# Accumulating the scan's output five steps behind instead of four, with gate, product and seeding steps moved to suit

## The chip, the cores and the metric

The kernel runs on one core of a Trainium2 chip. The metric is the device time of one execution in microseconds (us). The kernel before took 415.48, 416.75 and 416.8 us in three runs, median 416.75 us.

## The reference

One perceiver block on x (16 x 64 x 256) with context (16 x 256 x 256), all float32:

- `x + cross_attention(layernorm(x), ctx)`: 16 heads, masked softmax;
- `x + mamba(layernorm(x))` on the result: input projection to xi and z (512 channels each), a causal convolution of 4 taps and SiLU give xc; `delta = softplus(..)`; then for each channel and 16 states

```
h_t = exp(delta_t * A) * h_(t-1) + delta_t * B_t * xc_t
y_t = sum over states of h_t * C_t  + xc_t * D
```

  followed by `y * silu(z)` and the output projection;
- `x + ffn(layernorm(x))`, a gated feed-forward layer with quantized weights and activations.

The change touches the second of the three, the state-space scan, alone.

## The kernel before

Everything is held in on-chip memory; each engine runs its own list of instructions in order, written out by hand, and waits on semaphores that other engines raise. The attention takes the first 190 us or so, the scan the time from 191 us to about 368 us, the feed-forward part the rest (its first pieces are laced into the end of the scan).

The scan is cut into 64 half units, numbered `hu` 0 to 63 (`NHU`). Eight of them, four groups of 128 tokens times two halves of the 16 states, make a block: one group of 128 channels for 512 tokens. There are eight blocks, `i` 0 to 7. A half unit passes through these steps:

1. ScalarE computes the decays `exp(delta * A)` for four half units at a time, in eight instructions (`decay`, L1162; `slot(sl)` issues all eight, `half_slot` four).
2. TensorE computes the inflow into PSUM for two half units at once, `inflow(k, phase)`, L735, with k = hu // 2. It has two phases of eight matmuls; phase 0 waits until scan 2k-2 has ended, since the banks turn round in a ring of three. Scans 2k and 2k+1 need both phases.
3. VectorE scans: `scan(hu)`, L1572, into a ring of four buffers; it waits for the inflow, for its four decays' slot and for step 4 of `hu - 4`.
4. GpSimd multiplies by C: `weigh(hu)`, L1866, into another ring of four; it waits for the scan and for step 5 of `hu - 4`.
5. TensorE adds the eight states' parts into PSUM bank 5: `accumulate(hu)`, L745, eight transposing matmuls, in one go or in two groups of four.

When the eight half units of a block are in, VectorE multiplies bank 5 by the gates (`gate(i)`, L1581), and TensorE may then start the bank afresh with `xc * D` of the next block (`seed(i)`, L704), which waits for that gate.

Between these steps stand others. On VectorE: `convolve` (L1538) after scans 5, 9, 13 and 17; `u_of(i)` (L1593), the product of xc and delta for block i, which for i of 4 or more reads an operand that ScalarE has staged in a spare PSUM bank (`stage_xc`, L1178) behind its softplus (L1138) and the copies of the gates (`copy_gates`, L1066); `add_scan` and `ffn_statistics` (L1620, L1630). On TensorE, one extra task per k, all through one spare bank: input projections of the second half of the tokens (`in_proj`, L594 and L598), `x_proj` (L668), the turning of `u` (`turn_u`, L692, which waits for `u_of`), and pieces of the output projection. On GpSimd, `spread_b` (L1854) and, after weigh 48, 50 and 60, `offset_input` (L1875 to L1884), which waits for `ffn_statistics` on VectorE.

TensorE's order in step k is: inflow phase 0, half an accumulation, inflow phase 1, the other half, then the extra task and a second accumulation. With `LAG_ACC = 4` the two accumulations of step k are those of half units 2k-4 and 2k-3. At k = 5, 9, 13, ... (`block_ends`) the second one stands ahead of the extra task, which completes a block; at k = 6, 10, 14, ... (`next_block`) the seed of the next block follows the inflow. VectorE does `gate(i)` after scan 8(i+1)+2.

Of the kernel before, what the change touches and what calls it, by code (L numbers as in the profile page):

```python
# [33 lines left out]
NC = DI // P  # L34
# [16 lines left out]
NH, GT = 2, TG // P  # L51
HN = DS // NH
HU = 2 * HN * L
NHU = NG * NC * NH * GT
# [2 lines left out]
RING_H, RING_G, RING_X, RING_D = 4, 4, 6, 5  # L57
INFLOW_BANKS = (2, 6, 0)
Y_BANK, SPARE_BANK = 5, 4
LAG_ACC = 4  # L60
NT_ACT = 3


# [42 lines left out]
def build(nc, x, ctx_t, mask, wq, wkv, wproj, bproj, vecs, cons, win, wall, wout, wg, wu, wd, out):  # L106
    with ExitStack() as ctx:
# [362 lines left out]
        def _(pe):  # L470
# [224 lines left out]
            def seed(i, tts):  # L695

                if i == 0:
                    pe.wait_ge(bsb_ready, count(1))
                else:
                    pe.wait_ge(yz_ready, count(i))  # L700
                pe.wait_ge(consts, N_LATE_CONSTS)
                pe.wait_ge(xc_ready, count(i + 1))
                for tt in tts:
                    mm = pe.matmul(bank(Y_BANK)[:, tt * P:(tt + 1) * P],  # L704
                                   xc[:, i % RING_X, tt * P:(tt + 1) * P], diagd[:, i % NC],
                                   start=tt == 0, stop=False, skip_group_check=True)
                if tts[-1] == GT - 1:
                    mm.then_inc(y_seed, 1)
# [31 lines left out]
            def accumulate(hu, ns=range(HN)):  # L740

                e = Half(hu)
                pe.wait_ge(g_ready, count(hu + 1))
                for n in ns:
                    mm = pe.matmul(bank(Y_BANK)[:, e.tt * P:(e.tt + 1) * P], g_sb[:, hu % RING_G, n * P:(n + 1) * P], ident,  # L745
                                   start=False, stop=e.nh == NH - 1 and n == HN - 1, is_transpose=True,
                                   skip_group_check=True)
                if ns[-1] == HN - 1:
                    mm.then_inc(y_acc, 1)
# [87 lines left out]
            project(t7)  # L837
            turn_u(0, 6, (z_sb, 1))
            for k in range(NB):
                next_block, block_ends = k > 2 and k % 4 == 2, k % 4 == 1  # L840
                inflow(k, 0)
                if k == 1:
                    pe.wait_ge(z_late, count(1))
                    seed(0, (0, 1))
                elif k == 2:
                    seed(0, (2, 3))
                elif k > 2 and not next_block:
                    accumulate(2 * k - LAG_ACC, range(0, HN // 2))
                inflow(k, 1)
                if next_block:  # L850
                    seed(k // 4, range(GT))
                if next_block or k == 2:
                    accumulate(2 * k - LAG_ACC)
                elif k > 2:
                    accumulate(2 * k - LAG_ACC, range(HN // 2, HN))
                if k > 2 and block_ends:
                    accumulate(2 * k - LAG_ACC + 1)
                if k == 0:
                    turn_u(1, 1, (masked, NT * 16))
                    in_proj(0, NC + 2, Y_BANK, (bsb_ready, 1))  # L860
                    pe.wait_ge(y1_ready, count(NT))
                    scan_in(t7)
                if k == 1:
                    in_proj(0, NC + 3, SPARE_BANK, (xnt_ready, 2 * NT))
                if k == 2:
                    in_proj(1, 0, SPARE_BANK, (z_sb, NC - 1))
                if k == 3:
                    turn_u(2, SPARE_BANK, (conv_step, convolved(1, 0)))
                if k == 4:
                    in_proj(1, 1, SPARE_BANK, (ut_act, 1))  # L870
                if k == 6:
                    in_proj(1, 2, SPARE_BANK, (conv_step, convolved(1, 1)))
                if k == 7:
                    turn_u(3, SPARE_BANK, (conv_step, convolved(1, 2)))
                if k == 8:
                    in_proj(1, 3, SPARE_BANK, (ut_act, 2))
                if k in (10, 11):
                    x_proj(1, 2 * (k - 10), SPARE_BANK, (conv_step, convolved(1, 3)))
                    x_proj(1, 2 * (k - 10) + 1, SPARE_BANK, (conv_step, convolved(1, 3)))
                if k == 12:  # L880
                    turn_b(1, SPARE_BANK, (bsb_ready, 2))
                if k == 13:
                    in_proj(1, 4, SPARE_BANK, (bt_sb, 2))
                if k == 14:
                    turn_u(4, SPARE_BANK, (z_sb, NC))
                if k == 15:
                    in_proj(1, 5, SPARE_BANK, (ut_act, 3))
                if k == 16:
                    in_proj(1, 6, SPARE_BANK, (z_sb, NC + 1))
                if k == 17:  # L890
                    in_proj(1, 7, SPARE_BANK, (z_sb, NC + 2))
                if k == 18:
                    turn_u(5, SPARE_BANK, (z_sb, 2 * NC - 1))
                if k == 19:
                    turn_gated(0, 0, SPARE_BANK, (ut_act, 4))
                if k == 20:
                    turn_gated(0, 1, SPARE_BANK, (yz_sb, 1))
                if k == 21:
                    turn_u(6, SPARE_BANK, (yz_sb, 2))
                if k == 22:  # L900
                    pe.wait_ge(ut_act, count(5))
                    out_proj_of(0, 0, SPARE_BANK)
                if k == 23:
                    out_proj_of(0, 1, SPARE_BANK)
                if k == 25:
                    turn_u(7, SPARE_BANK, (x2_ready, 2))
                if k == 26:
                    turn_gated(0, 2, SPARE_BANK, (ut_act, 6))
                if k == 27:
                    turn_gated(0, 3, SPARE_BANK, (yz_sb, 3))  # L910
                if k == 28:
                    pe.wait_ge(yz_sb, count(4))
                    out_proj_of(0, 2, SPARE_BANK)
                if k == 29:
                    out_proj_of(0, 3, SPARE_BANK)
                if k == 30:
                    turn_input(0, SPARE_BANK)
                if k == 31:
                    turn_input(1, SPARE_BANK)
                if k >= 2 and not block_ends:  # L920
                    accumulate(2 * k - LAG_ACC + 1)
            accumulate(NHU - 4)
            gates(0)
            up(0)
# [416 lines left out]
        def _(dve):  # L1341
# [233 lines left out]
            def gate(i):  # L1575

                g, c = i // NC, i % NC
                dve.wait_ge(y_acc, count(NH * GT * (i + 1)))
                dve.wait_ge(z_silu, count(g + 1))
                gates = zst[:, g, :, c * P:(c + 1) * P]  # L1580
                dve.tensor_tensor(gates, bank(Y_BANK).rearrange("p (t d) -> p t d", t=GT), gates, ALU.mult  # L1581
                                  ).then_inc(yz_ready, 1)

            def u_of(i):

                g, c = i // NC, i % NC
                dve.wait_ge(delta_ready, count(i + 1))
                dve.wait_ge(xc_ready, count(i + 1))
                dve.wait_ge(ut_ready, count(i - 1))
                if g:  # L1590
                    dve.wait_ge(xc_staged, count(c + 1))
                x_of_block = bank(SPARE_BANK) if g else xc[:, ring_x(g, c)]
                dve.tensor_tensor(u_sb[:, i % 2], x_of_block, delta[:, ring_d(g, c)], ALU.mult  # L1593
                                  ).then_inc(u_ready, 1)

            def copy_late_gate():

                dve.wait_ge(inproj_ready, count(NC + 3))
                dve.tensor_copy(zst[:, 0, 2], bank(Y_BANK)).then_inc(z_late, 1)
# [110 lines left out]
            for hu in range(NHU):  # L1710
                scan(hu)
                if hu == 0:
                    copy_late_gate()
                    u_of(3)
                if hu % (NH * GT) == 2 and hu > NH * GT:
                    gate(hu // (NH * GT) - 1)
                if hu in (5, 9, 13, 17):
                    convolve(1, (5, 9, 13, 17).index(hu))
                if hu in (27, 35, 41, 49):
                    u_of(NC + (27, 35, 41, 49).index(hu))  # L1720
                if hu == 24:
                    copy_b(1, SPARE_BANK)
                if hu == 47:
                    add_scan(0, 0)
                if hu == 59:
                    add_scan(0, 1)
                if hu in (50, 52, 60, 61):
                    ffn_statistics((50, 52, 60, 61).index(hu))
                if hu in (54, 56):
                    input_scale((54, 56).index(hu))  # L1730
# [308 lines left out]
```

## Time and profile before

| | |
|---|---|
| three runs | 415.48, 416.75, 416.8 us |
| the profiled execution | 416.8 us, span 415.0 us |
| mean granted TensorE clock | 0.982 |
| busy: PE, DVE, ACT, POOL | 87%, 85%, 67%, 68% of the span |
| scans (VectorE, L1572) | 64, 142.9 us busy |
| weighing (GpSimd, L1866) | 64, 149.5 us busy |

The profile page lists, for one execution, how busy each engine was over the span from the first to the last instruction. The execution's own time is 1.8 us longer than its span. PE is TensorE, DVE VectorE, ACT ScalarE, POOL GpSimd, and Lnnn is a line of the kernel. A recorded duration is somewhat longer than the distance from one instruction's start to the next one's start on the same engine, since their ends and beginnings overlap.

### The profile page before, as it was taken

Reading aid. Unit: us, or ns where it says so; the run is one execution under the profiler, and the core shown is the slowest. Engines: PE = TensorE matmul, PEld = TensorE weight load, DVE = VectorE, ACT = ScalarE, POOL = GpSimd, SP = SyncE. Lnnn points to the kernel's source line nnn. Section 1 sums busy time; section 2 is a strip of 40 time slices with the busy share of each in tenths; the row PEclk is TensorE's granted clock in tenths of the full one; section 3 lists DMA queues with packets and bytes.
Section 4 is the critical chain, followed back from the end, with each engine's and each line's share of the span. In section 5 each row is a group of like instructions: output and inputs, shape, how many; then the busy total and the mean of one; then the engine's idle time right before and its main releaser. Section 6 shows DMA issues by size and latency. Waiting matters only on the chain.

```text
span 415.0 us, 8645 instructions
## 1 busy us (share of the span) xinstructions
PE 360.3 (87%) x2864; PEld 244.1 (59%) x2868; DVE 350.7 (85%) x727; ACT 276.0 (67%) x592; POOL 280.5 (68%) x329
## 2 busy tenths in 40 slices
PE   4899999989998999886987979999889778789694
PEld 2556767666766765453555656656666556457353
DVE  1558888777989778958999998999999999988785
ACT  1267589758966994489756685959974553265654
POOL 0056465555657472248997789999999699976820
PEclk9999999999999999999998999999999999999979
DMA  6971010010100000019300000375000000000001
GB/s 218 389 310 53 1 52 17 39 51 3 53 1 2 2 3 0 2 35 277 99 2 0 2 0 7 115 184 133 2 0 2 0 2 2 0 2 1 13 27 64
DMA packets 22623, 22.41 MB, mean 54 GB/s; under 512 B 1042, under 2 KB 20242, under 8 KB 22068
## 3 DMA queue, kind: packets, MB, share of 16 engines
q1 hardware_dynamic: 22020, 21.39, 16.6%
q8 instruction: 23, 0.38, 0.4%
q10 hardware_dynamic: 560, 0.48, 0.3%
q14 instruction: 20, 0.16, 0.1%
HBM read 20.75 MB, written 1.12 MB: 53 GB/s over the span
## 4 chain that ended last, share of the span: by engine, by line
PE 31%; DVE 23%; issue 15%; POOL 15%; ACT 13%; DMA 1%; DVEq 0%; POOLq 0%; PEldq 0%; ACTq 0%
POOL both L1866 10%; DVE both L1572 8%; PE ps L531 7%; PE ps L500 4%; PE ps L483 3%; PE ps L745 3%; ACT both L1162 3%; PE ps L735 2%; DVE both L1404 2%; PE ps L518 2%; PE ps L561 2%; ACT both L1002 2%; PE ps L548 2%; DVE xc L1538 1%; PE ps L668 1%
## 5 line engine op out<-in xcount | busy, mean ns | idle before, releaser
L1866 POOL TENSOR_TENSOR both<-both 128x1024 f32<-128x1024 f32 x64 | 149.5, 2370 | 7.7 <-DVE both L1572 7.1
L1572 DVE TENSOR_TENSOR_SCAN both<-both,ps 128x1024 f32<-128x1024 f32 x64 | 142.9, 2272 | 4.3 <-PE ps L735 3.8
L1812 POOL TENSOR_SCALAR both<-both,rden 128x256 f32<-128x256 f32 x128 | 61.6, 496 | 63.0 <-DVE rden L1411 62.9
L1162 ACT ACTIVATE both<-delta,a_neg 128x504 f32<-128x504 f32 x120 | 74.7, 703 | 14.8 <-DVE both L1572 14.7
L745 PE MATMUL ps<-con,both 128*128 128x128 f32 x512 | 72.8, 281 | 7.8 <-POOL both L1866 7.7
L1002 ACT ACTIVATE both<-both,negmax 128x256 f32<-128x256 f32 x128 | 63.3, 499 | 17.7 <-DVE negmax L1404 17.7
L745 PEld LDWEIGHTS ps<-con,both 128*128 128x128 f32 x512 | 57.0, 142 | 30.3 <-issue 16.8
L735 PE MATMUL ps<-both 32*128 32x256 f32 x512 | 46.0, 428 | 13.5 <-DVE both L1572 10.8
L1404 DVE CUSTOM_DVE_ANT_0 both<-ps,both 128x256 f32<-128x256 f32 x128 | 47.0, 418 | 6.7 <-PE ps L483 5.5
L531 PE MATMUL ps<-both 128*128 128x512 f32 x64 | 33.8, 653 | 7.4 <-DMA both<-in_ctx_t 6.0
L500 PE MATMUL ps<-con,both 128*128 128x128 f32 x256 | 38.2, 275 | 0.0
L500 PEld LDWEIGHTS ps<-con,both 128*128 128x128 f32 x256 | 30.6, 141 | 12.7 <-issue 8.0
L735 PEld LDWEIGHTS ps<-both 32*128 32x128 f32 x512 | 20.0, 182 | 29.1 <-DVE both L1572 15.5
L561 PE MATMUL ps<-both 128*128 128x256 f32 x128 | 31.1, 387 | 0.5 <-DVE both L1381 0.5
L1416 DVE COPY both<-ps 128x512 f32<-128x512 f32 x32 | 21.6, 677 | 10.2 <-PE ps L500 10.2
L1008 ACT ACTIVATE both<-ps 128x512 f32<-128x512 f32 x32 | 18.8, 588 | 14.9 <-PE ps L500 14.9
L561 PEld LDWEIGHTS ps<-both 128*128 128x128 f32 x128 | 23.1, 190 | 5.7 <-issue 2.3
L1795 POOL TENSOR_TENSOR vareps<-meanvar,eps 128x1 f32<-128x1 f32 x24 | 6.3, 261 | 27.2 <-DVE meanvar L1358 27.1
L1002 ACT ACTIVATION_READ_ACCUMULATOR both<-both,negmax 128x1 f32 x128 | 24.5, 191 | 0.0
L531 PEld LDWEIGHTS ps<-both 128*128 128x128 f32 x64 | 11.7, 204 | 19.7 <-issue 19.4
L483 PE MATMUL ps<-both 32*128 32x256 f32 x256 | 20.6, 399 | 3.1 <-DVE negmax L1404 2.1
L1538 DVE SCALAR_TENSOR_TENSOR xc<-ps,vec,xc 128x504 f32<-128x504 f32 (+2 forms) x24 | 17.5, 731 | 1.3 <-ACT xc L1094 0.6
(145 smaller groups left out, 604.1 us busy)
## 6 DMA issues: line engine op xcount, KB each, us to landing
both<-bounce SPq DMA_DIRECT2D x16, 512.0 KB, 5.6
both<-in_ctx_t SPq DMA_DIRECT2D x8, 512.0 KB, 3.7
both<-in_wg SPq DMA_DIRECT2D x1, 1024.0 KB, 9.2
both<-in_wu SPq DMA_DIRECT2D x1, 1024.0 KB, 10.9
both<-in_wd SPq DMA_DIRECT2D x1, 1024.0 KB, 12.7
win_sb<-in_win SPq DMA_DIRECT2D x1, 1024.0 KB, 14.5
resid<-in_x SPq DMA_DIRECT2D x1, 896.0 KB, 6.4
both<-in_wkv SPq DMA_DIRECT2D x1, 512.0 KB, 3.7
```

The costliest lines, as they stand in the source:

```text
L483: mm = pe.matmul(score_bank(tile, v)[:, bb * LK:(bb + 1) * LK], q2[rows, tile.par, hf, bb].rearrange("p r q -> p (r q)"), kt_sb[rows, tile ...
L500: tr = pe.transpose(pt_bank(tile, u)[:, (q * 2 + kt) * P:(q * 2 + kt + 1) * P], sm[:, u, q * LK + kt * P:q * LK + (kt + 1) * P], ident)
L531: mm = pe.matmul(kv_bank(tile, hf), wkv_sb[:, k, hf * P:(hf + 1) * P], ctx_sb[:, tile.par, k], start=k == 0, stop=k == KD - 1)
L561: mm = pe.matmul(kv_bank(tile, 1 - bb)[:, kt * D:(kt + 1) * D], ctx_sb[:, tile.par, k, bb * LK + kt * P:bb * LK + (kt + 1) * P], wkv_sb[:, ...
L735: mm = pe.matmul(bank(inflow_bank(hu) + sq).rearrange("p (n h t) -> p n h t", n=HN, h=2)[:, :, th], ut[rows, e.idx % 2, tt], bd[rows, e.nh ...
L745: mm = pe.matmul(bank(Y_BANK)[:, e.tt * P:(e.tt + 1) * P], g_sb[:, hu % RING_G, n * P:(n + 1) * P], ident, start=False, stop=e.nh == NH - ...
L1002: act.activation(s, s, ACT.Exp, scale=-1.0, bias=negmax[:, u, q:q + 1], accum_out=den[:, u, q:q + 1]).then_inc(expd, 1)
L1162: act.activation(da[sl % 2].rearrange("p (a s n t) -> p a s n t", a=GT, n=HN, s=2)[:, :, :, n, 1:L], delta[:, idx % RING_D].rearrange("p ( ...
L1404: dve.tensor_tensor_reduce(sm[:, u, q * LK:(q + 1) * LK], score_bank(tile, u)[:, q * LK:(q + 1) * LK], maskf[:, tile.par, q * LK:(q + 1) * ...
L1572: dve.tensor_tensor_scan(h_sb[:, hu % RING_H], da[e.slot % 2][:, e.tt * HU:(e.tt + 1) * HU], bank(inflow_bank(hu), 2), 0.0, ALU.mult, ALU. ...
L1812: pool.tensor_scalar(s, s, rden[:, u, q:q + 1], 1.0, ALU.mult, ALU.mult).then_inc(normed, 1)
L1866: pool.tensor_tensor(g_sb[:, hu % RING_G].rearrange("p (n s t) -> p s n t", n=HN, s=2), h_sb[:, hu % RING_H].rearrange("p (s n t) -> p s n ...
```

## The change

No instruction is added or removed. `LAG_ACC` becomes 5, so that step k accumulates half units 2k-5 and 2k-4. Every step from k = 3 on, the steps with a new block included, now splits the first accumulation around the second inflow phase, and the second accumulation stands ahead of the extra task, save at k = 6, 10, ..., 30, where the order is: extra task, seed, accumulation. A block is thus completed one step later, and VectorE's `gate(i)` moves from after scan 8(i+1)+2 to after scan 8(i+1)+3. `u_of(3)` moves from after scan 0 to after scan 12, `u_of(4)` from after scan 27 to after scan 26, and `u_of(5)` from after scan 35 to after scan 34. GpSimd's, ScalarE's and the DMA queues' lists stay as they are.

```diff
-LAG_ACC = 4
+LAG_ACC = 5
...
             for k in range(NB):
-                next_block, block_ends = k > 2 and k % 4 == 2, k % 4 == 1
                 inflow(k, 0)
                 if k == 1:
                     pe.wait_ge(z_late, count(1))
                     seed(0, (0, 1))
                 elif k == 2:
                     seed(0, (2, 3))
-                elif k > 2 and not next_block:
+                elif k > 2:
                     accumulate(2 * k - LAG_ACC, range(0, HN // 2))
                 inflow(k, 1)
-                if next_block:
-                    seed(k // 4, range(GT))
-                if next_block or k == 2:
-                    accumulate(2 * k - LAG_ACC)
-                elif k > 2:
+                next_block = k > 2 and k % 4 == 2
+                if k > 2:
                     accumulate(2 * k - LAG_ACC, range(HN // 2, HN))
-                if k > 2 and block_ends:
+                if k >= 2 and not next_block:
                     accumulate(2 * k - LAG_ACC + 1)
...
-                if k >= 2 and not block_ends:
+                if next_block:
+                    seed(k // 4, range(GT))
                     accumulate(2 * k - LAG_ACC + 1)
+            accumulate(NHU - 5)
             accumulate(NHU - 4)
...
                 scan(hu)
                 if hu == 0:
                     copy_late_gate()
+                if hu == 12:
                     u_of(3)
-                if hu % (NH * GT) == 2 and hu > NH * GT:
-                    gate(hu // (NH * GT) - 1)
                 if hu in (5, 9, 13, 17):
                     convolve(1, (5, 9, 13, 17).index(hu))
-                if hu in (27, 35, 41, 49):
-                    u_of(NC + (27, 35, 41, 49).index(hu))
+                if hu in (26, 34, 41, 49):
+                    u_of(NC + (26, 34, 41, 49).index(hu))
+                if hu % (NH * GT) == 3 and hu > NH * GT:
+                    gate(hu // (NH * GT) - 1)
```

## Rows read from the trace of the kernel before

**Rows 1.** Two lines by themselves: ns min/median/max, first and last start in us.
```profile
L1572 DVE TENSOR_TENSOR_SCAN both<-both,ps x64: 2256/2276/2289, 191.4 to 359.1; 128x1024 f32<-128x1024 f32 x64
...
L1866 POOL TENSOR_TENSOR both<-both x64: 2347/2366/2417, 195.3 to 365.0; 128x1024 f32<-128x1024 f32 x64
```

**Rows 2.** Busy time by stage: columns PE, PEld, DVE, ACT, POOL, clock, DMA, GB/s.
```profile
326.40:373.10 46.70, 38.18 (x297) 26.92 (x292) 44.33 (x50) 22.45 (x35) 43.49 (x32) 1.00 0.01 1
```

**Rows 3.** The scan's line: what VectorE waited for ahead of it (us, times).
```profile
  PE ps L735: 3.8, 6
```

**Rows 4.** GpSimd in order of time: start, duration, line, count, idle before and releaser.
```profile
280.87 41.84 POOL L1866 TENSOR_TENSOR both<-both 128x1024 f32<-128x1024 f32 x18
326.45 0.19 POOL L1875 TENSOR_TENSOR f_s<-f_s,eps 128x1 f32<-128x1 f32 x1 [3.74 <-DVE f_s L1633]
```

**Rows 5.** VectorE in order of time, 200 to 232 us.
```profile
201.65 4.46 DVE L1572 TENSOR_TENSOR_SCAN both<-both,ps 128x1024 f32<-128x1024 f32 x2 [0.19 <-PE ps L735]
...
221.28 0.67 DVE L1581 TENSOR_TENSOR zst<-ps,zst 128x512 f32<-128x512 f32 x1
221.86 6.63 DVE L1572 TENSOR_TENSOR_SCAN both<-both,ps 128x1024 f32<-128x1024 f32 x3
229.11 2.27 DVE L1538 SCALAR_TENSOR_TENSOR xc<-ps,vec,xc 128x504 f32<-128x504 f32 x3 [0.62 <-ACT xc L1094]
```

**Rows 6.** TensorE in order of time, 221 to 253 us.
```profile
221.42 1.52 PE L735 MATMUL ps<-both 32*128 32x256 f32 x16 [2.44 <-DVE both L1572]
...
224.66 1.88 PE L745 MATMUL ps<-con,both 128*128 128x128 f32 x8
226.37 1.89 PE L594 MATMUL ps<-xnt,win_sb 128*128 128x512 f32 x4
...
244.53 1.52 PE L735 MATMUL ps<-both 32*128 32x256 f32 x16 [2.44 <-DVE both L1572]
...
249.56 1.04 PE L745 MATMUL ps<-con,both 128*128 128x128 f32 x8
250.53 0.71 PE L735 MATMUL ps<-both 32*128 32x256 f32 x8
...
252.40 0.66 PE L745 MATMUL ps<-con,both 128*128 128x128 f32 x4
```

**Rows 7.** Busy time of one microsecond, columns as in rows 2.
```profile
223.00:224.00 1.00, 1.00 (x5) 1.00 (x6) 1.00 (x1) 0.00 (x0) 0.80 (x1) 0.50 0.00 0
```

**Rows 8.** ScalarE in order of time, 257 to 288 us.
```profile
257.04 4.96 ACT L1162 ACTIVATE both<-delta,a_neg 128x504 f32<-128x504 f32 x8 [1.63 <-DVE both L1572]
...
263.32 2.93 ACT L1138 ACTIVATE delta<-dtb,vec 128x512 f32<-128x512 f32 x4
...
266.82 0.60 ACT L1178 ACTIVATE ps<-xc 128x512 f32<-128x512 f32 x1
...
280.32 4.95 ACT L1162 ACTIVATE both<-delta,a_neg 128x504 f32<-128x504 f32 x8
286.15 0.60 ACT L1066 ACTIVATE zst<-ps 128x512 f32<-128x512 f32 x1 [0.88 <-PE ps L598]
286.84 0.60 ACT L1178 ACTIVATE ps<-xc 128x512 f32<-128x512 f32 x1
```

**Rows 9.** VectorE in order of time, 264 to 300 us.
```profile
264.28 0.67 DVE L1581 TENSOR_TENSOR zst<-ps,zst 128x512 f32<-128x512 f32 x1
...
267.55 0.69 DVE L1593 TENSOR_TENSOR u_sb<-ps,delta 128x512 f32<-128x512 f32 x1 [0.41 <-ACT ps L1178]
...
287.58 0.68 DVE L1593 TENSOR_TENSOR u_sb<-ps,delta 128x512 f32<-128x512 f32 x1
...
297.51 4.46 DVE L1572 TENSOR_TENSOR_SCAN both<-both,ps 128x1024 f32<-128x1024 f32 x2 [0.27 <-issue]
```

**Rows 10.** The SyncE queue in order of time, and that transfer's time to landing.
```profile
258.28 0.34 SPq L444 DMA_DIRECT2D dtb<-bounce  x1
...
dtb<-bounce SPq DMA_DIRECT2D x1, 256.0 KB, 3.2
```

## The prediction

> **What bounds the kernel now.** I read the lines of the scan and the weighing first, then VectorE and GpSimd in order of time, then what the scan's line waited for, and last TensorE and ScalarE around each wait. The 64 scans start between 191.4 and 359.1 us, the weighings between 195.3 and 365.0 [rows 1]; one follows another at 2.19 us (three are recorded as 6.63 us with an overlap of 0.07) [rows 5]. GpSimd runs 18 weighings without a gap from 280.87 to 322.71 us (2.32 us each), then idles 3.74 us until VectorE has the first layer statistics [rows 4], and from 326.4 to 373.1 us it is busy 43.49 of 46.7 us [rows 2]; the remainder lies between adjacent instructions. So there are two regimes. Up to 326.45 us VectorE sets the pace: a microsecond lost on VectorE moves GpSimd's restart by a microsecond. After it GpSimd works off a fixed list, and what VectorE loses there is hidden as long as it stays ahead. VectorE's waits ahead of scans are short, 3.8 us on TensorE in six places [rows 3]. None of them is for GpSimd, although TensorE, which stands between, could pass one on.
>
> The question is therefore when VectorE is through the statistics behind scan 50 (326.45 us, [rows 4]). I carry a delay D along that path; all durations are from the profiled execution of 416.8 us (span 415.0 us and 1.8 us around it), 0.05 us above the median of the runs shown.
>
> **The change part by part.** No work is added, so every cost is one of order.
>
> *Gate 0, later by one scan.* Scan 10 began at 219.08 us, one scan ahead of the gate at 221.28 [rows 5], and TensorE's burst followed it at 221.42 [rows 6]. In the new order TensorE runs inflow, four transposes, inflow, four transposes; such a group took 2.53 us (250.53 to 252.40 + 0.66) [rows 6]. Half unit 7, the last of the block, is thus complete at 221.42 + 2.53 = 223.95 us, and the gate can start just after 224.0. Scans 10 and 11 are over at 219.08 + 4.38 = 223.46: VectorE waits 0.55 us, where before it waited for nothing. Its clock adds to it. TensorE idled 2.44 us ahead of 221.42 [rows 6] and the granted clock was 0.50 at 223 us [rows 7], its lower level, 1.2 GHz; what precedes does not change. Eight transposes then took 1.71 us (224.66 to 226.37) instead of 0.97 (249.56 to 250.53) [rows 6], so four lose 0.37 us and the rest of the inflow some 0.25: 0.6 us more. The bounds are 0 (the clock falls elsewhere) and 0.6; I take 0.6, since it fell here. Gate 0 costs 1.15 us.
>
> *u_of(3) from scan 0 to scan 12.* It gives 0.6 us (u_of(5) at 287.58, next scan at 287.58 + 0.60 [rows 9]) back at the start, but scan 4 already waits for TensorE there (0.19 us at 201.65 [rows 5]) and then waits 0.8. Behind scan 12 nothing hides it: +0.6. Against it the convolution at 229.11 us loses its wait of 0.62 us (0.7 from start to start) [rows 5]: it came from the projection that TensorE began at 226.37 [rows 6], and that now stands ahead of the seed. What is late next is the scans themselves. D = 1.15 + 0.6 - 0.7 = 1.0 us at scan 14.
>
> *k = 10, gate 1.* TensorE needed 6.0 us from one burst to the next (244.53 to 250.53 [rows 6]) for two scans and a gate of VectorE, 4.96 us. The same groups stand there in another order, so again 6.0, and this chain sets scan 22. The gate's new wait of 0.55 us lies beside it and costs nothing. The waits that TensorE's load makes (most of rows 3) stay for the same reason. The x_proj behind k = 11 moves back by one accumulation, 0.97 us; its data reach ScalarE's softplus through a transfer issued at 258.28 that lands 3.2 us later, 261.5 [rows 10], 1.8 us ahead of 263.32 [rows 8]. That cover remains; if it did not, the price would be at most 0.97 us.
>
> *u_of(4) from behind scan 27 to behind scan 26.* This is the largest term. What it reads was staged by ScalarE at 266.82 + 0.60 = 267.42, and it began at 267.55, after 0.41 us of waiting [rows 8, 9]. ScalarE's chain to it (eight decays from 257.04, released by scan 23, then softplus, a copy, the staging [rows 8]) has no other release than scan 23, and is not in the diff; it moves by D alone. Before, VectorE used that time for gate 2 (from 264.28 [rows 9], 0.58) and scan 27 (2.19). In the new order both stand behind the product: VectorE waits from 264.28 + D to 267.55 + D, and then still has 2.19 + 0.58 = 2.8 us to do that it had done before. D = 3.8. Queued behind the wait are scan 27, gate 2 and all scans after; on TensorE turn_u(4), seed 3 and the second accumulation of k = 14. They are done within scan 27 and the gate, so the next inflow is on time.
>
> *u_of(5) from behind scan 35 to behind scan 34.* Before, it began at 287.58 when the staging had ended at 286.84 + 0.60 = 287.44 [rows 8, 9], so scan and staging came together. Scan 34 had ended at 284.8. ScalarE's chain here is a copy behind the projection of k = 16, eight decays (280.32, 4.98 from start to start as at 257.04), a copy (286.15) and the staging [rows 8]. That projection moves back by 0.97 us behind the second accumulation; the chain had 0.88 us of idle [rows 8], so the product starts within 0.1 us of the same time, plus D. Again scan 35 and gate 3 fall behind it: +2.8, D = 6.6.
>
> *After that.* Scan 40 waited for ScalarE's decays by 0.27 us [rows 9] and scan 38 for TensorE by 0.2 (one of the six of [rows 3]); both have slack now, -0.5. Gate 4 again lies beside TensorE's chain: 0. The statistics no longer stand behind gate 5: -0.6. D = 5.5 us when GpSimd resumes.
>
> *The tail.* GpSimd's list is the same from 326.45 us, VectorE begins scan 63 at 359.1 us, 5.9 us before GpSimd begins its weighing [rows 1], and new waits of VectorE at gates 5 and 6 are at most 0.55 us each: hidden. In this stretch the longer lag frees TensorE of waiting for weighings, but no later time hangs on that. The sum is 416.8 + 5.5 = **422.3 us**, 1.3% slower.
>
> **The rivals.**
>
> *Faster: the lag removes TensorE's stalls.* The place is the waits of VectorE on TensorE, 3.8 us [rows 3]. If TensorE came late because it waited in order for a weighing of half unit 2k-4, a lag of 5 would take that away, and if ScalarE also staged early, the time would be 416.8 - 3.8 - 0.6 = 412.4 us. It decides once the freed waits exceed those of the two products. For it: GpSimd has no gap for 42 us [rows 4]. Against: from 244.53 to 250.53 TensorE works through without idling [rows 6], so it is its own load. The Trainium skill (Perfetto Trace Analysis, Optimization Strategy) would have one look for gaps on the most contended engine and make the dependency start sooner, which is what the lag does; by that rule the time falls. I give it 0.06.
>
> *No change: the operands are staged early.* If the staging does not hold the two products, D is 1.0 - 0.5 - 0.6, about 0: 416.8 us. Against: the 0.41 us wait of the first [rows 9]. Chance 0.06.
>
> *One product waits, not both.* ScalarE could catch up by the second, since D gives it time: 416.8 + 2.7 = 419.5 us. Against: its chain hangs on TensorE's projections, which move with D. Chance 0.12.
>
> *The clock falls again.* During the two new waits TensorE stands still for about 2 us behind turn_u, as long as ahead of 221.42, where the clock halved [rows 6, 7]; ahead of 244.53 it idled as long and did not fall far enough to show, for its group is as fast. Each fall costs what eight transposes and an inflow cost more, 0.7 to 1.0 us: 424.1 us with both. The Trainium skill (TensorE: Matmul & The Clock Gate, HAM oscillation) says that a TensorE made to wait between bursts starts the next one throttled, and that half the throttled time is lost. Chance 0.14.
>
> **How the numbers follow.** The forecast has 0.62, by itself from 421.2 (the clock stays up at gate 0, and half a microsecond for the small terms) to 423.2. The two cases below 419 hold 0.12; the lower end lies at 419.3 to take in the single wait, the upper end at 424.4 for the clock. About 0.3%, 1.25 us, is what a measurement of this kernel can tell from no change. Faster by more than that: 0.07. Within it: 0.06. Slower: 0.87, from the forecast, the single wait and the clock.
>
> **What would show it.** In the profile after, u_of(4) and u_of(5) on VectorE stand behind idle times of about 3 us each whose releaser is ScalarE's staging, L1178 of before; the first gate stands behind 0.5 to 1.2 us of TensorE's transposes, and the convolution behind scan 13 has no wait. GpSimd's gap ahead of its first offset is there, and from there to the end the two executions have the same length. The prediction is wrong if the two products have no wait, if VectorE's waits on TensorE shrink by more than 2 us before the statistics, or if the stretch behind the statistics shortens, which would mean that GpSimd's list was not what held it.

## The result

The changed kernel takes 424.87 to 429.02 us in 17 executions, against 415.48 to 416.8 us before; the ratio is 1.0248, 95% interval 1.0215 to 1.0282, some 10 us more. (Four further executions, three near 431.5 us and one of 870.03 us, lie far above the others and are left out of the ratio.) Run again as one of the experiments (e5), it took 425.8 us in the median against 416.35, ratio 1.0251 (1.0225 to 1.0278). The forecast was 422.3 us with a range up to 424.4: the direction was right, and the size was little more than half of what was measured.

The profiled execution took 425.23 us, span 423.4 us, 8.4 us over the span before. First the page's two costliest groups and two views by line (ns of one, then idle time ahead of it by releaser); every line number is lower by one or two on these engines than before:

```profile
L1865 POOL TENSOR_TENSOR both<-both 128x1024 f32<-128x1024 f32 x64 | 149.8, 2362 | 18.6 <-PE ps L745 12.5
L1570 DVE TENSOR_TENSOR_SCAN both<-both,ps 128x1024 f32<-128x1024 f32 x64 | 143.0, 2272 | 5.7 <-PE ps L735 5.7
...
  DVE u_sb L1591: 5.7, 2
...
  PE ps L745: 2.8, 5
```

A scan and a weighing cost what they did [rows 1]. VectorE waits 5.7 us for inflows in nine places (six and 3.8 us before, [rows 3]), 5.7 us in two places for ScalarE's staging (the third line is out of the view of L1176, L1178 of before), and 2.8 us in five places for the last transposes of a block ahead of a gate (the fourth, of L1579). GpSimd now idles 12.5 us for accumulations, which looks like the largest loss and is none: VectorE never waits for GpSimd in the scan, and GpSimd itself still waits for VectorE's statistics at the end of this stretch (2.58 us, below).

VectorE in order of time, the changed kernel (start, duration, line, count, idle before and its releaser):

```profile
219.21 4.45 DVE L1570 TENSOR_TENSOR_SCAN both<-both,ps 128x1024 f32<-128x1024 f32 x2
224.99 0.69 DVE L1579 TENSOR_TENSOR zst<-ps,zst 128x512 f32<-128x512 f32 x1 [1.33 <-PE ps L745]
...
230.57 2.25 DVE L1536 SCALAR_TENSOR_TENSOR xc<-ps,vec,xc 128x504 f32<-128x504 f32 x3
...
242.66 2.27 DVE L1536 SCALAR_TENSOR_TENSOR xc<-ps,vec,xc 128x504 f32<-128x504 f32 x3 [0.84 <-ACT xc L1092]
...
270.15 0.69 DVE L1591 TENSOR_TENSOR u_sb<-ps,delta 128x512 f32<-128x512 f32 x1 [3.13 <-ACT ps L1176]
...
279.25 4.46 DVE L1570 TENSOR_TENSOR_SCAN both<-both,ps 128x1024 f32<-128x1024 f32 x2 [1.26 <-PE ps L735]
...
294.20 0.69 DVE L1591 TENSOR_TENSOR u_sb<-ps,delta 128x512 f32<-128x512 f32 x1 [2.56 <-ACT ps L1176]
...
303.30 8.82 DVE L1570 TENSOR_TENSOR_SCAN both<-both,ps 128x1024 f32<-128x1024 f32 x4 [1.26 <-PE ps L735]
```

Read against rows 5 and 9: the first gate waits 1.33 us; the convolution behind scan 13, which had a wait of 0.62, has none; both products wait for the staging. All this the forecast had. Three waits it had not: 0.84 us ahead of the convolution behind scan 17, and 1.26 us ahead of scans 30 and 38. In all three TensorE is behind. Its own list there:

```profile
235.07 0.71 PE L735 MATMUL ps<-both 32*128 32x256 f32 x8 [1.54 <-DVE both L1570]
...
237.24 2.82 PE L745 MATMUL ps<-con,both 128*128 128x128 f32 x12
...
270.99 0.63 PE L692 MATMUL ps<-con,u_sb 128*128 128x128 f32 x4 [0.86 <-DVE u_sb L1591]
273.67 1.67 PE L704 MATMUL ps<-diagd,xc 128*128 128x128 f32 x8 [2.05 <-DVE zst L1579]
275.14 1.91 PE L745 MATMUL ps<-con,both 128*128 128x128 f32 x8
...
297.73 1.82 PE L704 MATMUL ps<-diagd,xc 128*128 128x128 f32 x8 [2.05 <-DVE zst L1579]
299.34 1.92 PE L745 MATMUL ps<-con,both 128*128 128x128 f32 x8
```

At 275.14 and 299.34 us eight transposes take 1.9 us instead of 1.04 [rows 6]; those of 237.24 us, slow as well, are twelve. Each time this comes behind a stretch in which TensorE did little but wait. Single microseconds of the changed kernel show what changed (columns as in rows 2, the clock third from last):

```profile
238.00:239.00 1.00, 1.00 (x6) 1.00 (x5) 1.00 (x1) 1.00 (x2) 0.47 (x1) 0.50 0.00 0
275.00:276.00 1.00, 1.00 (x7) 1.00 (x7) 1.00 (x2) 1.00 (x3) 1.00 (x2) 0.50 0.86 124
299.00:300.00 1.00, 1.00 (x7) 1.00 (x7) 1.00 (x2) 0.99 (x3) 0.53 (x1) 0.50 0.00 0
```

The granted clock is at its lower level, 1.2 GHz, in each. Between 226.4 and 393 us the kernel before never left the upper one:

```profile
226.40:393.00 166.60, 146.07 (x1150) 100.44 (x1152) 154.40 (x145) 106.38 (x159) 150.01 (x103) 1.00 0.11 29
```

The delay along VectorE's path, from the start of the same scan in both traces:

| up to scan | before | after | delay | grew by | forecast | cause |
|---|---|---|---|---|---|---|
| 0 | 191.44 | 191.72 | 0.28 | 0.28 | 0 | attention, differs by execution |
| 14 | 231.30 | 232.74 | 1.44 | 1.16 | 1.0 | gate 0, its clock, u_of(3), the freed convolution |
| 18 | 242.19 | 244.85 | 2.66 | **1.22** | 0 | clock fall at 238 us, in this execution |
| 22 | 252.54 | 255.14 | 2.60 | -0.06 | 0 | gate 1 beside TensorE's chain |
| 28 | 268.15 | 273.54 | 5.39 | 2.79 | 2.8 | u_of(4) |
| 30 | 272.52 | 279.25 | 6.73 | **1.34** | 0 | clock fall at 275 us |
| 36 | 288.18 | 297.59 | 9.41 | 2.68 | 2.8 | u_of(5) |
| 38 | 292.77 | 303.30 | 10.53 | **1.12** | -0.2 | clock fall at 299 us |
| 50 | 322.85 | 332.95 | 10.10 | -0.43 | -0.3 | scan 40's wait gone |

GpSimd is released for its first offset at 335.95 us against 326.45 [rows 4], 9.5 us later, since the statistics come ahead of gate 5 (-0.6). Gate 7, the last, is 9.5 us later too. Here are GpSimd's and VectorE's line of the changed kernel, and VectorE's of the kernel before:

```profile
335.95 0.19 POOL L1874 TENSOR_TENSOR f_s<-f_s,eps 128x1 f32<-128x1 f32 x1 [2.58 <-DVE f_s L1631]
...
378.06 0.69 DVE L1579 TENSOR_TENSOR zst<-ps,zst 128x512 f32<-128x512 f32 x1 [0.17 <-PE ps L745]
...
368.56 0.69 DVE L1581 TENSOR_TENSOR zst<-ps,zst 128x512 f32<-128x512 f32 x1 [0.17 <-PE ps L745]
```

So GpSimd's list holds the stretch between, as forecast. The part behind gate 7 is 1.1 us shorter than before (45.3 against 46.4 us), at a mean granted clock of 0.96 against 0.92: the clock fell twice there before, and once in this execution. That is not the change's doing as far as the runs show: in the profiles of the experiments this part takes 44.7 to 46.6 us, for kernels of either order.

The two profiles differ by 8.4 us, the executions by some 10. The profiled one is among the fastest of the changed kernel, at a mean granted clock of 0.976; the one of 429.02 us has 0.963 and those near 431.5 us have 0.959. The slower ones thus spend more time at the lower clock; where in the kernel is not on record.

### The profile page after: what moved, and what is told of

Same layout as the page of the kernel before. It is cut to its first block, busy times and chain, and to the rows that moved or that the text cites. A ratio compares the mean times of both kernels' runs of the same rounds, so it can differ in the third digit from the quotient of the medians.

```text
span 423.4 us, 8649 instructions
## 1 busy us (share of the span) xinstructions
PE 364.6 (86%) x2868; PEld 246.3 (58%) x2868; DVE 350.2 (83%) x727; ACT 276.4 (65%) x592; POOL 280.5 (66%) x329
## 3 DMA queue, kind: packets, MB, share of 16 engines
HBM read 20.75 MB, written 1.12 MB: 52 GB/s over the span
## 4 chain that ended last, share of the span: by engine, by line
PE 34%; DVE 28%; issue 15%; ACT 11%; POOL 10%; DMA 1%; DVEq 1%; POOLq 0%; PEldq 0%; ACTq 0%
DVE both L1570 12%; PE ps L531 7%; POOL both L1865 6%; PE ps L745 4%; PE ps L500 3%; PE ps L735 3%; PE ps L483 3%; DVE xc L1536 2%; DVE both L1402 2%; PE ps L518 2%; PE ps L561 2%; ACT both L1000 2%; PE ps L548 2%; PE ps L704 2%; ACT both L1146 1%
## 5 line engine op out<-in xcount | busy, mean ns | idle before, releaser
L1865 POOL TENSOR_TENSOR both<-both 128x1024 f32<-128x1024 f32 x64 | 149.8, 2362 | 18.6 <-PE ps L745 12.5
L745 PE MATMUL ps<-con,both 128*128 128x128 f32 x512 | 74.5, 289 | 2.0 <-POOL both L1865 1.9
L745 PEld LDWEIGHTS ps<-con,both 128*128 128x128 f32 x512 | 58.1, 146 | 24.0 <-issue 19.2
L735 PE MATMUL ps<-both 32*128 32x256 f32 x512 | 47.2, 439 | 16.1 <-DVE both L1570 14.1
L500 PE MATMUL ps<-con,both 128*128 128x128 f32 x256 | 38.2, 275 | 0.0
L500 PEld LDWEIGHTS ps<-con,both 128*128 128x128 f32 x256 | 30.6, 141 | 12.7 <-issue 8.0
L483 PE MATMUL ps<-both 32*128 32x256 f32 x256 | 20.6, 399 | 3.1 <-DVE negmax L1402 2.1
```

The source lines that it names most:

```text
L483: mm = pe.matmul(score_bank(tile, v)[:, bb * LK:(bb + 1) * LK], q2[rows, tile.par, hf, bb].rearrange("p r q -> p (r q)"), kt_sb[rows, tile ...
L500: tr = pe.transpose(pt_bank(tile, u)[:, (q * 2 + kt) * P:(q * 2 + kt + 1) * P], sm[:, u, q * LK + kt * P:q * LK + (kt + 1) * P], ident)
L735: mm = pe.matmul(bank(inflow_bank(hu) + sq).rearrange("p (n h t) -> p n h t", n=HN, h=2)[:, :, th], ut[rows, e.idx % 2, tt], bd[rows, e.nh ...
L1865: pool.tensor_tensor(g_sb[:, hu % RING_G].rearrange("p (n s t) -> p s n t", n=HN, s=2), h_sb[:, hu % RING_H].rearrange("p (s n t) -> p s n ...
```

## The experiments

Theory A: two waits of VectorE for the staging, and falls of TensorE's clock behind waits that the new order makes. Theory B: the longer lag and the later gates themselves. Theory C: the clock is a symptom, and TensorE's order holds the scans up. Each ratio is to the kernel before, run alongside on the same chip.

### The changed kernel with two products back (e1)

```diff
-                if hu in (26, 34, 41, 49):
-                    u_of(NC + (26, 34, 41, 49).index(hu))
+                if hu in (27, 35, 41, 49):
+                    u_of(NC + (27, 35, 41, 49).index(hu))
```

> The changed kernel with u_of(4) and u_of(5) back behind scans 27 and 35 (ahead of the gates there). Theory A (the two products wait for ScalarE's staging, and TensorE, left idle behind those waits, falls to its lower clock): scans 27 and 35 go back into the waits (2 x 2.2 us) and the two clock falls at 274 and 298 us go (1.3 + 1.1 us): 418.5 to 419.5 us. Theory B (the longer lag and the later gates cost the time, through TensorE finishing blocks late and GpSimd waiting for accumulations): about as the changed kernel, 424 to 426 us.

Measured: 419.34 us, ratio 1.0067 (1.0028 to 1.0105), against 1.0248 for the whole change. VectorE, in order of time:

```profile
270.09 0.69 DVE L1591 TENSOR_TENSOR u_sb<-ps,delta 128x512 f32<-128x512 f32 x1 [0.95 <-ACT ps L1176]
...
290.58 0.69 DVE L1591 TENSOR_TENSOR u_sb<-ps,delta 128x512 f32<-128x512 f32 x1 [0.38 <-ACT ps L1176]
```

The first product starts at 270.09 us, where the changed kernel has it at 270.15: one scan more or less ahead of it moves it by nothing, so ScalarE's chain sets it. The two waits shrink by 2.2 us each, and the clock falls at 275 and 299 us are gone; the one at 237 us is still there. Theory B falls: with lag and gates as changed, three quarters of the loss is gone.

### The two products alone, on the kernel before (e2)

```diff
-                if hu in (27, 35, 41, 49):
-                    u_of(NC + (27, 35, 41, 49).index(hu))
+                if hu in (26, 34, 41, 49):
+                    u_of(NC + (26, 34, 41, 49).index(hu))
```

> The kernel before with u_of(4) and u_of(5) moved to behind scans 26 and 34 (behind the gates there) and nothing else. Theory A: scan 27 and scan 35 stand behind the waits, 2.2 us each, 421.2 us; with a clock fall of TensorE in either wait up to 1.3 us more each, up to 423.5 us. Theory B: 416.5 to 417.5 us.

Measured: 422.03 us, ratio 1.0124 (1.0079 to 1.0170), some 5 us. VectorE waits 2.60 and 1.70 us for the staging, and TensorE, idle meanwhile, is slow behind the first; three lines of VectorE and three of TensorE:

```profile
253.29 4.46 DVE L1572 TENSOR_TENSOR_SCAN both<-both,ps 128x1024 f32<-128x1024 f32 x2 [2.59 <-PE ps L735]
...
276.93 4.46 DVE L1572 TENSOR_TENSOR_SCAN both<-both,ps 128x1024 f32<-128x1024 f32 x2 [1.39 <-PE ps L735]
283.30 4.46 DVE L1572 TENSOR_TENSOR_SCAN both<-both,ps 128x1024 f32<-128x1024 f32 x2 [1.90 <-PE ps L735]
...
246.69 1.92 PE L745 MATMUL ps<-con,both 128*128 128x128 f32 x8
251.28 0.71 PE L735 MATMUL ps<-both 32*128 32x256 f32 x8
...
273.42 1.23 PE L735 MATMUL ps<-both 32*128 32x256 f32 x8 [2.78 <-DVE both L1572]
```

Up to 265 us this kernel's instructions are those of the kernel before in the same order, and yet at k = 10 TensorE took 7.66 us from one burst to the next (243.62 to 251.28) where it had taken 6.00 [rows 6], and VectorE waited 2.59 us ahead of scan 22 instead of 0.94. Nothing differs but the clock, which fell here in this execution and not in that one. So a fall where TensorE's chain sets the scans costs 1.65 us; the forecast priced one at 0.7 to 1.0. The fall behind the first product (at 273 to 279 us) cost more still: VectorE waits 1.39 and 1.90 us ahead of scans 30 and 32, where it had waited nothing and 0.59 us, 2.7 us in all. Behind the second product the clock did not fall.

### The lag and the gates alone (e3)

e1 with `u_of(3)` back behind scan 0 as well.

> The changed kernel with all three u_of back where they were (3, 4 and 5), so the longer lag, the new order on TensorE and the later gates alone. Theory A: what is left is gate 0 (0.6 to 1.2 us), one gate behind each of the two products (0.6 us each), less the 0.6 us of the statistics ahead of gate 5 and 0.4 us at scan 40: 417.5 to 419 us. Theory B: 424 to 426 us.

Measured: 417.43 us, ratio 1.0024 (0.9999 to 1.0048). Changed alone, the lag of 5, TensorE's new order and the later gates cost some 1 us, if anything. It gains nothing either: the waits of rows 3 are TensorE's load, as the forecast had it. The difference to e1 in the medians is 1.9 us, for `u_of(3)`, within the spread of both (416.6 to 420.1 and 418.1 to 424.3 us). From scan 0 to GpSimd's first offset the two profiles differ by 0.4 us only (136.9 us in e3, 137.3 in e1); the rest is not explained.

### The changed kernel with TensorE kept at work (e4, e5, e6, e12)

The changed kernel again was run with the next: e5.

> The changed kernel as it is, on the same chip as the next three. Theory A and theory C alike: 425 to 427 us, with falls of TensorE's clock near 223, 237, 274 and 298 us in most executions.

Measured: 425.8 us. The early fall is at 212 us in its profile and not at 223, where it was expected; the clock is at 0.50 at 237, 274 and 298 us, as in the first profile:

```profile
237.00:238.00 1.00, 1.00 (x10) 0.35 (x7) 0.20 (x2) 0.95 (x2) 0.27 (x1) 0.50 0.00 0
274.00:275.00 1.00, 1.00 (x7) 1.00 (x6) 1.00 (x1) 1.00 (x3) 1.00 (x1) 0.50 0.74 159
298.00:299.00 1.00, 1.00 (x6) 1.00 (x6) 1.00 (x1) 0.99 (x2) 1.00 (x1) 0.50 0.00 0
```

e4 and e6 repeat transposes in `turn_u`, and e4 an inflow phase, which writes the same values again:

```diff
 # inflow, e4 only
-                for q in range(P // QR):
+                for q in list(range(P // QR)) * ({5: 3}.get(k, 1) if phase else 1):
 # turn_u; e6: {4: 5, 5: 5}
-                for tt in range(GT):
+                for tt in list(range(GT)) * {3: 4, 4: 5, 5: 5}.get(i, 1):
```

> The changed kernel with work repeated on TensorE where it would idle, rewriting the same values: the second inflow phase of k = 5 three times, the transposes of u 3 four times, of u 4 and u 5 five times. Theory A: the clock stays up from 200 us to the end of the scan, VectorE's two waits of 3.1 and 2.6 us for the staging stay, and 0.6 + 1.2 + 1.3 + 1.1 us come back: 421 to 422 us. Theory C (the clock is a symptom; TensorE's order, not its speed, holds the scans up): 425 us or, by the added work, more.

> The changed kernel with the transposes of u 4 and u 5 alone repeated five times on TensorE (k = 14 and k = 18). Theory A: the falls behind the two waits go, 1.3 + 1.1 us less than the changed kernel: 423 to 424 us; those near 223 and 237 us stay. Theory C: as the changed kernel.

Measured: e4 422.18 us, ratio 1.0140 (1.0086 to 1.0193); e6 424.26 us, ratio 1.0215 (1.0175 to 1.0255); both lie 0.2 to 0.3 us above theory A's figures. In e6's profile both falls behind the products are gone, with the waits for the staging unchanged. TensorE, then VectorE:

```profile
271.15 2.37 PE L692 MATMUL ps<-con,u_sb 128*128 128x128 f32 x20 [0.87 <-DVE u_sb L1591]
273.83 1.16 PE L704 MATMUL ps<-diagd,xc 128*128 128x128 f32 x8 [0.31 <-DVE zst L1579]
274.83 1.04 PE L745 MATMUL ps<-con,both 128*128 128x128 f32 x8
...
270.31 0.69 DVE L1591 TENSOR_TENSOR u_sb<-ps,delta 128x512 f32<-128x512 f32 x1 [3.13 <-ACT ps L1176]
...
273.70 8.81 DVE L1570 TENSOR_TENSOR_SCAN both<-both,ps 128x1024 f32<-128x1024 f32 x4
```

Sixteen transposes more on TensorE, in the 2 us in which it waited for gate 2, and four scans now follow one another without a wait, where scan 30 had 1.26 us. The order of TensorE's work is unchanged but for the repeats, so theory C falls at these two places: adding work makes the scans earlier. The gain of e6 over e5 is 1.5 us in the medians, with four executions of each and intervals that touch, and 2.2 us in the profiles (spans of 424.2 and 422.0 us), against the 2.4 expected.

One part of the expectation missed, and it matters. Up to k = 14 e6 runs the changed kernel's instructions in the same order, but its clock did not fall at 237 us. It fell at 247 us instead, at k = 10 (two microseconds of e6, columns as in rows 2):

```profile
237.00:238.00 1.00, 1.00 (x12) 1.00 (x11) 1.00 (x1) 1.00 (x2) 0.68 (x2) 1.00 0.00 0
248.00:249.00 1.00, 1.00 (x9) 0.93 (x6) 0.00 (x0) 1.00 (x2) 0.09 (x1) 0.50 0.00 0
```

There it cost more: from scan 14 to scan 22 the delay grows by 1.57 us in e6, by 1.16 us in the changed kernel. In e4 the clock fell at 247 us too, and at 223. GpSimd resumes at 333.28 us in e4 and at 333.37 in e6, so up to there the further repeats of e4 earned nothing; the 2 us between the two profiles lie behind the scan.

e12 fills the last two places as well, with transposes of the identity into the free spare bank, and drops e4's repeated inflow:

```diff
+                if k in (5, 9):
+                    pe.wait_ge(conv_step, count(convolved(1, 1 if k == 5 else 3)))
+                    for _ in range(14):
+                        pe.transpose(bank(SPARE_BANK)[:, 0:P], ident, ident)
```

> The changed kernel with the same 14 transposes at k = 5 and k = 9, the transposes of u 3 four times, of u 4 and u 5 five times. Theory A: no fall of the clock from 200 us to the end of the scan, so only the waits for order and for the staging are left, the forecast's 5.5 us less the 0.6 us for gate 0's clock: 421.0 to 422.2 us. Theory C: 424 us or more.

Measured: 422.17 us, ratio 1.0128 (1.0093 to 1.0164), some 5.3 us over the kernel before, as theory A had it. Its profiled execution was its slowest, with falls before 221 us; from there the clock holds, over a stretch of 115 us in which the changed kernel has 0.95 on the mean (the line is e12's):

```profile
225.00:340.00 115.00, 105.78 (x869) 73.73 (x869) 105.25 (x65) 79.93 (x123) 100.78 (x52) 1.00 0.16 40
```

There the delay to the trace of before grows by 4.7 us from scan 14 to scan 50 (the forecast's terms for it add up to 5.1); in the changed kernel's by 8.7. The difference of 4.0 us is what the falls cost in that execution. The falls before 221 us are why e12's was slow all the same: its scan 14 is 6.1 us late, the changed kernel's 1.4. Over all executions the intervals of e12 and of the changed kernel (1.0225 to 1.0278 in e5) lie apart: keeping TensorE at work gives back about half of the loss.

### The gates in the products' waits (e7), and with the clock held (e8)

e3 with `gate(i)` ahead of `u_of(4)` and `u_of(5)` behind scans 27 and 35 instead of behind them; e8 adds `{5: 3, 9: 3}` to the inflow's and `{3: 4}` to `turn_u`'s repeats.

> The longer lag and the later gates alone, with u_of(4) and u_of(5) behind scans 27 and 35 as before the change, and behind the gates there instead of ahead of them. Theory A: both gates (0.58 us each) fall into time in which VectorE waits for the staging, so 1.0 to 1.1 us less than with the gates behind the products (e3): 416.3 us. Theory B: no faster than e3.

> e7 with the second inflow phase of k = 5 and k = 9 three times and the transposes of u 3 four times, to hold TensorE's clock where it waits for VectorE. Theory A: 0.5 to 1.2 us less than e7, some 415.5 us, about 0.3% less than before the change. Theory C: no faster than e7.

Measured: e7 418.01 us, ratio 1.0049 (1.0020 to 1.0078); e8 417.86 us, 1.0042 (1.0012 to 1.0072). Both expectations missed: nothing gained. VectorE, TensorE and ScalarE in e7:

```profile
269.16 0.69 DVE L1579 TENSOR_TENSOR zst<-ps,zst 128x512 f32<-128x512 f32 x1 [0.96 <-PE ps L745]
269.76 0.68 DVE L1591 TENSOR_TENSOR u_sb<-ps,delta 128x512 f32<-128x512 f32 x1
...
268.46 0.66 PE L745 MATMUL ps<-con,both 128*128 128x128 f32 x4
...
268.41 0.60 ACT L1176 ACTIVATE ps<-xc 128x512 f32<-128x512 f32 x1
```

The gate waits for TensorE's last transposes (to 269.12 us), which end no earlier than the staging (269.01), so it takes nothing off. I had looked at VectorE's free time and not at when the gate's operand is there. From scan 22 to GpSimd's first offset e7's and e8's profiles both lose 1.0 us against that of before, and e3's loses nothing: this order is the worse one. The held clock did what was expected of it in e8's profile: from scan 14 to scan 22 the delay grows by 1.07 us in e7, with a fall at 235 us, and not at all in e8, without one. The medians (418.01 and 417.86 us) do not resolve it.

### Two parts on the kernel before (e9, e10), and a fill there (e11)

e9: the inflow's second phase three times at k = 5 and 9. e10: `u_of(3)` alone behind scan 12. e11: the fill of e12 on the kernel before.

> The kernel before with the second inflow phase of k = 5 and k = 9 three times, to keep TensorE working ahead of the first two blocks' ends. Theory A (a fall of the clock there costs the scans 0.6 us at k = 6 and 1.7 us at k = 10, in the executions in which it comes): 0.5 to 1 us less than the kernel before, 415.5 to 416 us. Theory C: no faster than before.

> The kernel before with u_of(3) alone moved from behind scan 0 to behind scan 12. Theory A: VectorE waits 0.62 us there for the first tap in the kernel before, so the move is hidden behind it: scan 14 within 0.1 us of before, 416.5 to 417.1 us. By the forecast's price without that cover it would be 0.6 us more.

> The kernel before with 14 transposes of the identity into the free spare bank in TensorE's idle time ahead of k = 6 and k = 10 (behind the convolutions, some 1.8 of the 2.4 us). Theory A: no fall near 222 and 246 us, so 0.6 us less than before at k = 6, and the executions in which k = 10 fell lose 1.7 us less: 415.3 to 416.2 us. Theory C: as before or slower.

Measured: e9 416.41 us, ratio 0.9992 (0.9961 to 1.0022); e10 416.98 us, 1.0005 (0.9965 to 1.0044); e11 415.22 us, 0.9993 (0.9972 to 1.0014). The expectation of e9 missed: the repeats still left TensorE idle for 1.57 us ahead of k = 6 and of k = 10 (2.44 before; 0.24 and 0.44 in e11), and the clock fell at k = 6 and k = 10 of the profiled execution, with the same 2.59 us ahead of scan 22 as in e2. e10 bears out the cover: the product stands in front of scan 13, and the next convolution has lost its wait. In e11's profile the clock is up from 201 us to 405 us, and the convolution's 0.7 us are gone; the median is 0.7 us under the kernel before, but the ratio's interval holds 1. It is the nearest to a version that beats both kernels, and it is not shown to. VectorE in e10, and e11's clock:

```profile
225.89 0.91 DVE L1593 TENSOR_TENSOR u_sb<-xc,delta 128x512 f32<-128x512 f32 x1
226.72 2.27 DVE L1572 TENSOR_TENSOR_SCAN both<-both,ps 128x1024 f32<-128x1024 f32 x1
228.91 2.24 DVE L1538 SCALAR_TENSOR_TENSOR xc<-ps,vec,xc 128x504 f32<-128x504 f32 x3
...
200.00:405.00 205.00, 179.78 (x1422) 123.46 (x1426) 191.44 (x185) 133.04 (x194) 176.06 (x120) 1.00 0.10 26
```

## Why the prediction was off

- **What bounds it.** Right. VectorE's arrival at the statistics moved GpSimd's restart by 9.5 us and the last gate by the same.
- **Gate 0, u_of(3), the convolution.** Forecast 1.0 us at scan 14, measured 1.16. The first clock fall came where it was put, which was luck in part: in e5 it came at 212 us.
- **k = 10.** Right: 6.0 us of TensorE again (247.18 to 253.13), nothing lost at scan 22.
- **u_of(4) and u_of(5).** Forecast 2.8 us each, measured 2.79 and 2.68; e1 shows that the product's start does not depend on its place.
- **Scans 38 and 40, the statistics, the tail.** Behind scan 38 the delay shrinks by 0.43 us, and by 0.6 more with the statistics; the forecast had 0.3 (scan 38's own 0.2 came earlier) and 0.6. The 0.2 us of scan 38 is not one of the six waits of rows 3, as the forecast says: those stand ahead of scans 4, 22, 24, 32, 34 and 46 and make up the 3.8 us without it. The stretch behind the statistics, called equal, was 1.1 us shorter. The forecast had named that as a sign that GpSimd's list was not what held it; but all of it lies behind gate 7, so the list did hold.
- **The step that failed** stands at the end of u_of(4): TensorE's turn_u, seed and accumulation "are done within scan 27 and the gate, so the next inflow is on time". The seed can start only behind the gate, and then at half speed; the inflow came 1.1 us later than the delay up to there accounts for (276.98 against 270.49 us), and scan 30 by 1.34 us. At u_of(5) the same cost 1.12 us. The order alone would still have been on time, as e6 shows: with the clock up, the four scans behind the gate have no wait. The text named the clock as a rival, with 0.14, and put a fall at 0.7 to 1.0 us; its price was the slower transposes and inflow alone. Where TensorE's chain sets the pace, the whole stretch at the lower clock counts: 1.65 us and 2.7 us in e2.
- **A third fall was missing.** At k = 7 the second accumulation moved ahead of turn_u(3). Before, it stood behind it and filled most of the time until scan 14 ended; now TensorE waits 1.54 us there (0.66 before), and in the profiled execution the clock falls at k = 8. That cost 1.22 us. The forecast checked each k for TensorE's total and not for where in it the idle time lies. The place is not fixed: e6 has the same wait of 1.54 us and no fall behind it, and falls at k = 10.

The forecast's terms add up to 5.5 us at the statistics; less the 0.28 us from the attention the measured delay is 9.2 us, and the three falls make 3.7 of it. The Trainium skill (TensorE: Matmul & The Clock Gate, HAM oscillation) says that a TensorE made to wait between bursts runs the next one throttled. The traces agree in all three places and in both profiles of the changed kernel, but not as a certainty: behind the same 1.54 us e6 shows no fall. I had cited it and given it too little chance, because before k = 10 the engine had idled as long (2.44 us) without a fall [rows 6]. e2 and e9 show that this was the luck of one execution.

That the falls are of the waits' making is shown at the two products (e1, e6). Ahead of scan 22 it rests on counting profiles. All six with the lag of 5 and nothing repeated up to there have one fall between scans 14 and 22 (the changed kernel, e1, e3, e5 and e7 at k = 8, e6 at k = 10), and the delay grows by 1.07 to 1.57 us. The two with repeated work in all three of TensorE's waits there (e8, e12) have none, and it grows by nothing. With the lag of 4, two have none (the kernel before, e10) and e2 has one at k = 10. These counts speak for the new order making a fall there more frequent, but the kernel before pays for one in some of its executions too: how much of the 1.2 us the change costs on the mean stays open.

## What to carry to other kernels

When an operation is moved ahead in the list of a saturated engine, first ask when its operand is there: if another engine's chain sets that, what stood in the wait before now stands behind it, at its full length. Then follow the wait to TensorE: behind a new wait its clock may drop to half (here behind waits of 1.54 to 2.78 us, and not in every execution), and each fall cost another 1.1 to 2.7 us where its chain was tight. Find the idle stretches of TensorE in the new order, not its total load.

## What was not expected of the hardware

Sixteen transposes of no use, laid into TensorE's wait, made the scans behind them earlier by some 1.3 us. And executions of one kernel differ by where the clock falls: at k = 10 the kernel before took 6.00 us in one trace and, with the same instructions, 7.66 us in another (e2). Its executions lie between 414.3 and 421.2 us, and the mean granted clock goes with them, 0.992 in the fastest and 0.974 in the slowest. One profile of each kernel would have put the fall at k = 8 down to the change as a fixed cost; the profiles of e6 and e2 show that it is not one.
